# First layer of a graph network: hyperedges moved onto partitions, coefficients contracted on TensorE

## Chip, cores and metric

The kernel runs on the eight cores of one Trainium2 chip. Each core works alone on one of the eight batches; nothing is exchanged. The metric is the device time of the slowest core, in microseconds.

## The reference, cut to what matters

Four graph layers follow each other on x (1024 nodes, 64 features per core), each as x = x + layer(relu(layernorm(x))). The change is in the first layer alone:

```python
def _L0_gnn_ref(x, H, adj, nhid, W, W_ind, a_node, a_gn, a_ge, fcW, fcb, av):
    h = x @ W
    s = leaky_relu(h @ a_node, 0.2)
    alpha = softmax(where(H.T > 0, s, NEG))                  # hyperedge x node
    agg = einsum('ben,bnf->bef', alpha, h)                   # 64 hyperedges x 64 features
    beta = sigmoid((h @ a_gn)[:, None, :] + (agg @ a_ge)[:, :, None])
    all_he = beta[..., None] * h[:, None] + (1 - beta[..., None]) * agg[:, :, None]
    industry = einsum('nm,bmf->bnf', adj / deg, x @ W_ind)
    all_he, he = elu(all_he), elu(agg)                       # all_he: edge x node x feature
    se = tanh(he @ fcW + fcb) @ av
    coefs1 = softmax(where(H > 0, se[:, None, :], NEG))      # node x hyperedge
    g = einsum('bne,benf->bnf', coefs1, all_he)
    pair = stack([industry, g], axis=2)
    coefs2 = softmax(tanh(pair @ fcW + fcb) @ av)
    return einsum('bnk,bnkf->bnf', coefs2, pair)
```

The large object is all_he: 64 hyperedges x 1024 nodes x 64 features, 4.2 million values per core, each through an elu and then weighted and summed over the hyperedges. Both kernels split elu(v) into v + r + exp(-r) - 1 with r = max(-v, 0), so that the linear part is summed apart and only r + exp(-r) has to be made for every edge.

## The kernel before, in words

`layer0` writes the instructions of each engine out by hand, in one block per engine; each engine's own order is that of the text, and semaphores alone tie the engines together. There is no scheduler. Adjacency rows come in by four DMAs of 1 MB (`S_in[0]` to `S_in[3]`, two row tiles of 128 each); they serve for the masks of the second layer (`mask_of`), and, turned by TensorE (`turn_rows`) and copied out of PSUM (`untie`), for the industry product.

In the loop, two hyperedges by 64 features lie on the 128 partitions and the 1024 nodes on the free axis: 32 steps of 128x1024. In step s TensorE copies beta of the two hyperedges to their 64 rows each (`b_in`, into `ps_a` or `ps_b`); VectorE makes zc = (h - agg) * beta (`zc_step`); ScalarE makes r = relu(-zc - agg) (`relu_step`) and exp(-r) (`exp_step`); GpSimd adds the two into r; TensorE copies the coefficients of the two hyperedges to their rows (`c_in`, into `ps_d`); VectorE multiplies (`u`); and TensorE folds the two halves of the partitions with the fixed matrix `fold`, summing over all steps in `ps_c`. c_in and the fold run three steps (LAG) behind. The industry product, the degrees of the nodes and the weights of the second layer lie between these steps. beta and the coefficients are held as a high and a low float32r half (`bhl`, `chl`) for these copies.

Behind the loop the sum is combined with the linear part into g, the scores of g and industry go through TensorE and tanh, the mix is formed with features on partitions, turned back by TensorE and added to x. GpSimd then writes ones on the diagonal of the adjacency for the third layer, which uses the same tile `pairs`.

Two helpers record most matmuls of the loop: `product` (L177) for full weights of 128x128, and `each_half` (L194) for weights of 128x64 with output rows in two halves. In the names of the views "64*128" is rows by columns of the weights. A float32 matmul shows as two matmuls, each with a weight load of its own, a float32r one as one.

Of the kernel before, what the change touches and what calls it, by code (L numbers as in the profile page):

```python
# [14 lines left out]
F = 64  # L15
# [10 lines left out]
def layer0(nc, ctx, x_in, x, hx, mask, pairs, ident, fold, eps, adj, others, H, W, W_ind, a_node, a_gn, a_ge, fcW,  # L26
# [24 lines left out]
    av_rep, av_neg = sb("av_rep", [P, P]), sb("av_neg", [P, P])  # L51
    ones, sel = sb("ones", [P, P]), sb("sel", [P, PAIRS, 2, F], F32R)
    deg = sb("deg", [P, 3, NT])
    xhh, xll = sb("xhh", [P, N], F32R), sb("xll", [P, N], F32R)
    h_t, xw = sb("h_t", [P, N]), sb("xw", [P, NT, F])
    al, al_t, al_peak = sb("al", [E, N]), sb("al_t", [P, NT, E]), sb("al_peak", [E, 1])
    agg2, nagg2 = sb("agg2", [P, PAIRS]), sb("nagg2", [P, PAIRS])
    agg_d, agg_inv, age_prod = sb("agg_d", [P, 2, F]), sb("agg_inv", [P, 1]), sb("age_prod", [P, F])
    he_e, he, u_t = sb("he_e", [F, E]), sb("he", [F, E]), sb("u_t", [P, E])
    age_raw, age = sb("age_raw", [P, 1]), sb("age", [P, 1])  # L60
    beta, share, bhl, chl = sb("beta", [P, N]), sb("share", [P, N]), sb("bhl", [P, N], F32R), sb("chl", [P, N], F32R)
    lc_stat = sb("lc_stat", [P, 3, NT])
    split, sign = sb("split", [P, N]), sb("sign", [P, 1])
    hlin, ind = sb("hlin", [P, HALF]), sb("ind", [P, HALF])
    zc, ex, u = ([sb(f"{n}{i}", [P, N]) for i in range(2)] for n in ("zc", "ex", "u"))
    r = [sb(f"r{i}", [P, N]) for i in range(4)]

    squares = zc[0][:, halves[0]].rearrange("p (k f) -> p k f", f=F)
    tiles_of = lambda t: t.rearrange("p (k f) -> p k f", k=NT)
    pair = r[0][:].rearrange("p (k c f) -> p k c f", k=NT, f=F)  # L70
    c_n = r[2][:].rearrange("p (k c e) -> p k c e", k=NT, e=E)
    lc, h_rows = (tiles_of(r[3][:, c]) for c in halves)
    h_n = zc[1][:, 0:NT * (F + 1)].rearrange("p (k f) -> p k f", f=F + 1)
    scrap = other_t = beta[:]
    tg, ti = zc
    g_t, mix, res, base = (t[:, halves[0]] for t in (r[2], r[0], r[1], u[0]))
# [21 lines left out]
    with nc.Block() as block:  # L98
# [27 lines left out]
        def _(pool):  # L126
# [31 lines left out]
            for s in range(PAIRS):  # L158
                pool.wait_ge(S["ex_done"], s + 1)
                nc.gpsimd.tensor_tensor(r[s % 4][:], r[s % 4][:], ex[s % 2][:], ALU.add).then_inc(S["t_done"], 1)  # L160
# [1428 lines left out]
```

## Time and profile before

| | |
|---|---|
| median of 3 runs | 459.01 us (458.73 to 461.06) |
| profiled execution, slowest core | 459.65 us, span 457.6 us (core 2) |
| spans of the eight cores | 452.9 to 457.6 us |
| busy in the span: PE, DVE, ACT, POOL | 388.1, 314.8, 303.5, 160.0 us |
| PE instructions | 3030 weight loads, 3030 matmuls |
| the first layer's share of the span | 0 to about 146 us |

The span runs from the first to the last instruction of the slowest core; the execution's own time is a little longer. Times in the rows are microseconds from the span's start, on core 2. PE is a matmul, PEld a weight load, DVE VectorE, ACT ScalarE, POOL GpSimd, SP the engine that issues the DMAs. A row of the timeline has the start, the duration, the engine, the line, what was written from what, and how often in a row; in brackets the idle time before it and what ended that. PEclk is the granted share of TensorE's full clock.

### The profile page before, as it was taken

How to read it: one execution, taken by the hardware profiler on the slowest of the kernel's cores; microseconds unless marked ns; L12 is line 12 of the kernel's file. 1: busy time of each engine (PE TensorE's matmuls, PEld its weight loads, DVE VectorE, ACT ScalarE, POOL GpSimd, SP SyncE). 2: the span in 40 equal slices, each digit the busy share in tenths (PEclk: the TensorE clock that was granted, in tenths of full speed). 3: DMA queues.
4: the chain of work that ended last, by engine and by line, in shares of the span. 5: the costliest groups of instructions: out<-in, count | busy, mean ns of one | idle time of the engine just before them, and what ended most of it. 6: DMA issues, size and time to landing. Idle time of an engine off the chain costs nothing. (4 is left out here: it accounts for less than half of the span.)

```text
span 457.6 us, 7841 instructions; the slowest of 8 cores (452.9 to 457.6 us)
## 1 busy us (share of the span) xinstructions
PE 388.1 (85%) x3030; PEld 193.3 (42%) x3030; DVE 314.8 (69%) x571; ACT 303.5 (66%) x465; POOL 160.0 (35%) x134
## 2 busy tenths in 40 slices
PE   7566899898995788999999999999997879587683
PEld 6454334333341244444444444444442444364452
DVE  4477888999937697666666776767523855784683
ACT  5354888999843597676767685858543845964881
POOL 3200688999952164333334342424300001000000
PEclk9867799999997999999999999999999998798798
DMA  5760000000000000000000000000000000000001
GB/s 126 251 130 5 0 2 0 0 0 1 0 3 1 0 1 1 1 1 1 2 1 1 0 2 1 1 1 0 1 2 1 1 1 0 1 1 1 2 1 23
DMA packets 9316, 6.56 MB, mean 14 GB/s; under 512 B 7104, under 2 KB 8256, under 8 KB 9280
## 3 DMA queue, kind: packets, MB, share of 16 engines
q1 hardware_dynamic: 9280, 6.07, 5.2%
q8 instruction: 24, 0.39, 0.3%
q14 instruction: 12, 0.10, 0.1%
HBM read 5.81 MB, written 0.26 MB: 13 GB/s over the span
## 5 line engine op out<-in xcount | busy, mean ns | idle before, releaser
L647 DVE CUSTOM_DVE_ANT_0 l_prob<-l_ps_score,mask 128x1024 f32<-128x1024 f32 x72 | 87.9, 1223 | 52.8 <-PE l_ps_score L853 52.1
L665 POOL TENSOR_SCALAR l_prob<-l_prob,l_rowinv 128x1024 f32<-128x1024 f32 x64 | 71.6, 1119 | 113.7 <-DVE l_rowinv L661 113.6
L654 ACT ACTIVATE l_prob<-l_prob,l_negmax 128x1024 f32<-128x1024 f32 x72 | 82.8, 1150 | 18.5 <-DVE l_negmax L647 18.5
L160 POOL TENSOR_TENSOR l_r<-l_r,l_ex 128x1024 f32<-128x1024 f32 x32 | 75.9, 2388 | 36.0 <-ACT l_ex L537 35.9
L853 PE MATMUL l_ps_score<-y,xt 64*128 64x512 f32 x256 | 71.0, 631 | 1.5 <-DVE y L984 1.0
L687 ACT ACTIVATE l_pt<-l_ps_turn 128x512 f32<-128x512 f32 x72 | 43.0, 598 | 42.0 <-PE l_ps_turn L675 41.5
L675 PEld LDWEIGHTS l_ps_turn<-ident,l_prob 64*128 64x128 f32 x1152 | 46.5, 138 | 53.1 <-issue 45.4
L675 PE MATMUL l_ps_turn<-ident,l_prob 64*128 64x64 f32 x1152 | 48.8, 224 | 9.3 <-DVE l_pt L694 8.7
L702 PE MATMUL l_ps_z<-l_pt,twin 128*64 128x512 f32 x224 | 56.6, 608 | 0.0
L694 DVE COPY l_pt<-l_ps_turn 128x512 f32<-128x512 f32 x72 | 48.5, 674 | 7.8 <-PE l_ps_turn L675 7.8
L531 ACT ACTIVATE l_r<-l_zc,l_nagg 128x1024 f32<-128x1024 f32 x32 | 36.6, 1145 | 15.6 <-DVE l_zc L371 15.6
L485 DVE TENSOR_TENSOR l_u<-l_r,l_ps_d 128x1024 f32<-128x1024 f32 x32 | 39.0, 1220 | 10.8 <-PE l_ps_d L177 8.3
L853 PEld LDWEIGHTS l_ps_score<-y,xt 64*128 64x128 f32 x256 | 20.3, 186 | 41.4 <-DVE l_negmax L647 25.7
L194 PE MATMUL l_ps_c<-l_u,fold 128*64 128x512 f32 x128 | 34.1, 611 | 0.0
L537 ACT ACTIVATE l_ex<-l_r 128x1024 f32<-128x1024 f32 x32 | 33.3, 1043 | 0.0
L177 PE MATMUL l_ps_d<-l_chl,l_sel 128*128 128x512 f32 x64 | 24.3, 462 | 5.3 <-DVE l_u L485 4.3
L177 PEld LDWEIGHTS l_ps_d<-l_chl,l_sel 128*128 128x128 f32 x64 | 10.1, 196 | 32.9 <-DVE l_u L485 27.0
L1316 PE MATMUL layer_turn<-ident,layer_prob 64*128 64x64 f32 x256 | 13.7, 260 | 12.1 <-ACT layer_prob L1481 8.1
L1476 ACT ACTIVATE layer_prob<-layer_ps_d,layer_values 128x1024 f32<-128x1024 f32 x16 | 17.5, 1105 | 6.1 <-PE layer_ps_d L1305 6.1
L371 DVE SCALAR_TENSOR_TENSOR l_zc<-l_h_t,l_agg,l_ps_a 128x1024 f32<-128x1024 f32 x16 | 20.4, 1276 | 0.1
L371 DVE SCALAR_TENSOR_TENSOR l_zc<-l_h_t,l_agg,l_ps_b 128x1024 f32<-128x1024 f32 x16 | 20.4, 1275 | 0.0
L1316 PEld LDWEIGHTS layer_turn<-ident,layer_prob 64*128 64x128 f32 x256 | 11.4, 167 | 19.3 <-ACT layer_prob L1481 19.3
(303 smaller groups left out, 556.3 us busy)
## 6 DMA issues: line engine op xcount, KB each, us to landing
pairs<-in_adj_dram SPq DMA_DIRECT2D x4, 1024.0 KB, 15.2
l_ww<-in_L_gnn_Wh_dram SPq DMA_DIRECT2D x2, 256.0 KB, 16.5
x<-in_x_dram SPq DMA_DIRECT2D x1, 256.0 KB, 3.2
l_r<-in_L_gnn_H_dram SPq DMA_DIRECT2D x1, 256.0 KB, 3.6
l_wo<-in_L_gnn_W_out_dram SPq DMA_DIRECT2D x1, 256.0 KB, 15.2
out_dram<-x SPq DMA_DIRECT2D x1, 256.0 KB, 2.6
l_w_in<-in_L_gnn_W_dram SPq DMA_DIRECT2D x2, 32.0 KB, 2.7
l_fcw<-in_L_gnn_fcW_dram SPq DMA_DIRECT2D x2, 32.0 KB, 6.3
```

Source lines behind the costliest of these rows:

```text
L160: nc.gpsimd.tensor_tensor(r[s % 4][:], r[s % 4][:], ex[s % 2][:], ALU.add).then_inc(S["t_done"], 1)
L371: stt(out=zc[s % 2][:], in0=h_t[:], scalar=agg2[:, s:s + 1], in1=(ps_a, ps_b)[s % 2][:], op0=ALU.subtract, op1=ALU.mult).then_inc(S["zc_do ...
L485: tt(u[n % 2][:], r[n % 4][:], ps_d[:], ALU.mult).then_inc(S["u_done"], 1)
L531: fn(r[s % 4][:], zc[s % 2][:], ACT.Relu, bias=nagg2[:, s:s + 1], scale=-1.0).then_inc(S["r_done"], 1)
L647: self.nc.vector.tensor_tensor_reduce(out=self.prob[i % 4][:], in0=score, in1=mask, scale=-1.0, scalar=3.0e38, op0=ALU.add, op1=ALU.min, a ...
L654: self.nc.scalar.activation(self.prob[i % 4][:], self.prob[i % 4][:], ACT.Exp, bias=self.negmax[:, c], scale=-1.0, accum_out=self.rowsum[: ...
L665: self.nc.gpsimd.tensor_scalar(self.prob[i % 4][:], self.prob[i % 4][:], self.rowinv[:, i % 4:i % 4 + 1], 1.0, ALU.mult, ALU.mult).then_in ...
L675: last = self.nc.tensor.transpose(self.ps_turn[j][:, m * F:(m + 1) * F], self.prob[i % 4][rows, m * P:(m + 1) * P], ident[rows, rows])
L687: self.nc.scalar.activation(self.part(u, i, 0), self.ps_turn[0][:].rearrange("p (m n) -> p m n", n=F), ACT.Copy).then_inc(self.untied[0], 1)
L694: self.nc.vector.tensor_copy(self.part(u, i, 1), self.ps_turn[1][:].rearrange("p (m n) -> p m n", n=F))\
L702: last = self.nc.tensor.matmul(self.ps_z[q * F:(q + 1) * F, :], values[m], self.pt[u % 2][:, m, q * HALF:(q + 1) * HALF], start=(m == 0), ...
L853: last = nc.tensor.matmul(slot(u, i)[:, halves[q]], rows[part, i * P:(i + 1) * P], columns[q][part, :], start=True, stop=True)
```

## The change

The first layer alone is rewritten, with two small adjustments in the second.

- The 64 hyperedges lie on partitions, twice: the lower half of the partitions holds features 0 to 31, the upper 32 to 63. The free axis is the nodes, 512 at a time. A step f makes one feature of each half for one half of the nodes: 64 steps of 128x512. TensorE spreads one row of h to the 64 hyperedge rows of each half (`spread`, three buffers in `ps_a` and the lower half of `ps_b`); VectorE makes (h - agg) * (-beta) out of PSUM with agg as a column per partition and `nbeta` from memory (`zc_step`); GpSimd subtracts agg again and clips at 0 (r); ScalarE makes exp(-r) for two steps at once. r and exp(-r) are kept in chunks of eight steps, two chunks deep; the second buffer of each is the adjacency tile `pairs`, free by then.
- `contract` takes the coefficients of 32 nodes (64 hyperedges x 32) as weights and four features of the same 32 nodes as 128 moving columns, on eight tiles of 64x32. The 32x32 results hold what is wanted on the diagonal only. A first matmul in bfloat16 puts -1e30 off the diagonal, r and exp(-r) are added to it, and VectorE takes the maximum over each row of 32 (`take`). A call of contract does two tiles of 128 nodes; four calls do a chunk, one chunk behind the spreads.
- The industry product gives nodes on partitions, with a column of ones for the degrees (`industry`); the linear part comes from two small products (`linear`). Both, and the weights of the second layer, use the upper half of `ps_b` one after the other.
- The mix is formed by nodes, on x itself, with scores that come from matmuls with one moving column.
- Gone are the float32r splits of beta and of the coefficients, b_in, c_in, u, the fold, the relu on ScalarE, the addition on GpSimd, the degrees on ScalarE and the turning back of the result.
- Since `pairs` is overwritten, the second layer loads the adjacency again (four DMAs of 1 MB) and GpSimd writes its diagonal during the fourth head.

```diff
+            def spread(f):
+                if f >= SPREADS:
+                    after("zc_done", f - SPREADS + 1)
+                nc.tensor.matmul(spread_in[f % SPREADS], flat(sel[:, f // 2]), hhl[:, halves[f % 2]], start=True, stop=True)\
+                    .then_inc(S["spread"], 1)
+            def industry(k):
+                if k == 4:
+                    after("ind_out")
+                for m in range(NT):
+                    last = nc.tensor.matmul(groups(spare)[:, k % 4, :], adj_t[:, m, k * P:(k + 1) * P], xw[:, m, :],
+                                            start=(m == 0), stop=(m == NT - 1))
+                last.then_inc(S["ind_made"], 1)
+            def contract(j, b):
+                to = (ps_c, ps_d)[b // 2]
+                if b == 0:
...
+                    after("ex_done", STEPS * (j + 1))
+                if j >= 1 and b % 2 == 0:
+                    after("taken", 4 * (j - 1) + 2 * (b // 2) + 2)
+                for k in (2 * b, 2 * b + 1):
+                    for source in (None, r[j % 2], ex[j % 2]):
+                        for cg in range(P // BLK):
+                            n = slice(k * P + cg * BLK, k * P + (cg + 1) * BLK)
+                            for c, rows in enumerate(rows_of):
+                                first = c * HALF + k % TPH * STEPS * BLK
+                                out = to[cg * BLK:(cg + 1) * BLK, first:first + STEPS * BLK]
+                                if source is None:
+                                    nc.tensor.matmul(out, blk_one[rows], blk_off[rows].rearrange("p s n -> p (s n)"),
+                                                     start=True, stop=False)
+                                else:
+                                    part = source[rows].rearrange("p (s q) n -> p s (q n)", q=2)[:, :, n]
+                                    last = nc.tensor.matmul(out, c_e[rows, n], part, start=False,
+                                                            stop=(source is ex[j % 2]))
+                last.then_inc(S["contracted"], 1)
...
+                if 1 <= j <= 4 and i in (0, 5):
+                    industry(2 * (j - 1) + i // 5)
+                if j == 5 and i in (0, 5):
+                    linear(i // 5)
+                if i in (3, 4, 6, 7):
+                    contract(j - 1, (3, 4, 6, 7).index(i))
...
+            def zc_step(f):
+                j, i = divmod(f, CH)
+                if j >= 2 and i == 0:
+                    after("contracted", 4 * (j - 1))
+                after("spread", f + 1)
+                stt(out=r[j % 2][:, i, :], in0=spread_in[f % SPREADS], scalar=agg2[:, f // 2:f // 2 + 1],
+                    in1=nbeta[:, halves[f % 2]],
+                    op0=ALU.subtract, op1=ALU.mult).then_inc(S["zc_done"], 1)
+            def take(j, part, q):
+                after("contracted", 4 * j + 2 * part + 2)
+                src = (ps_c, ps_d)[part][:, halves[q]].rearrange("p (k s n) -> p k s n", s=STEPS, n=BLK)
+                first = q * SHARE + j * STEPS
+                nc.vector.tensor_reduce(g[:, :, part, first:first + STEPS], src, AX.X, ALU.max).then_inc(S["taken"], 1)
...
+            for f in range(F):
+                part = r[f // CH % 2][:, f % CH, :]
+                after("zc_done", f + 1)
+                nc.gpsimd.tensor_scalar(part, part, agg2[:, f // 2:f // 2 + 1], 0.0, ALU.subtract, ALU.max).then_inc(S["r_done"], 1)
...
-            mask_of(0)
-            after("hn")
...
-            for k in range(1, 3):
-                mask_of(k)
-            after("al_turned")
+            mask_of(1)
+            after("al_turned")
             nc.vector.tensor_copy(flat(al_t[:]), ps_d[:, 0:NT * E]).then_inc(S["al_out"], 1)
```

How the instructions of two engines stand now. First TensorE in the middle of the loop before, one step and the start of the next (`l_ps_d` takes the coefficients, `l_ps_a` and `l_ps_b` beta, `l_ps_c` the sums; L177 is product, L194 each_half):

```order
L177 MATMUL l_ps_d<-l_chl,l_sel 128x512 x2
L177 MATMUL l_ps_b<-l_bhl,l_sel 128x512 x2
L194 MATMUL l_ps_c<-l_u,fold 64x512 x2
L177 MATMUL l_ps_d<-l_chl,l_sel 128x512 x2
L177 MATMUL l_ps_a<-l_bhl,l_sel 128x512 x2
```

The same engine in the changed kernel, from the last of three spreads in chunk 1 (L226) over the first call of contract (L264 and L268) to the next industry block (L234):

```order
L226 MATMUL l_ps_b<-l_hhl,l_sel 128x512
L264 MATMUL l_ps_c<-l_blk_off,l_blk_one 32x128 x8
L268 MATMUL l_ps_c<-l_r,l_c_e 32x128 x8
L268 MATMUL l_ps_c<-l_ex,l_c_e 32x128 x8
L264 MATMUL l_ps_c<-l_blk_off,l_blk_one 32x128 x8
L268 MATMUL l_ps_c<-l_r,l_c_e 32x128 x8
L268 MATMUL l_ps_c<-l_ex,l_c_e 32x128 x8
L226 MATMUL l_ps_a<-l_hhl,l_sel 128x512
```

Six large matmuls per step of 1024 columns became 48 small ones per call, with single spreads between the calls.

Next VectorE ahead of the loop before, from the first mask (L361) over the copy of the turned attention (L397) to the division by the sum (L402):

```order
L361 TENSOR_SCALAR mask<-pairs 128x1024
L392 COPY l_xw<-l_ps_a 128x512
L361 TENSOR_SCALAR mask<-pairs 128x1024 x2
L397 COPY l_al_t<-l_ps_d 128x512
L356 COPY l_adj_t<-l_ps_a 128x8x128
L361 TENSOR_SCALAR mask<-pairs 128x1024
L402 RECIPROCAL l_agg_inv<-l_ps_d 128x1
```

The same place in the changed kernel (L409 is the mask, L453 the copy, L456 the low half of h, L459 the division):

```order
L409 TENSOR_SCALAR mask<-pairs 128x1024
L449 COPY l_xw<-l_ps_a 128x8x64
L409 TENSOR_SCALAR mask<-pairs 128x1024
L453 COPY l_al_t<-l_ps_d 128x512
L456 TENSOR_TENSOR l_hhl<-l_ps_b,l_hhl 64x512 x2
L459 RECIPROCAL l_agg_inv<-l_ps_d 128x1
```

The third mask, the first that needs the second DMA of the adjacency, and the copy of the first turned block stand behind the division now.

And VectorE in the loop before (zc_step L371, u L485):

```order
L371 SCALAR_TENSOR_TENSOR l_zc<-l_h_t,l_agg,l_ps_a 128x1024
L485 TENSOR_TENSOR l_u<-l_r,l_ps_d 128x1024
L371 SCALAR_TENSOR_TENSOR l_zc<-l_h_t,l_agg,l_ps_b 128x1024
L485 TENSOR_TENSOR l_u<-l_r,l_ps_d 128x1024
```

and now, at the end of chunk 1 and the beginning of chunk 2 (zc_step L420, take L429):

```order
L420 SCALAR_TENSOR_TENSOR pairs<-l_ps_a,l_agg,l_nbeta 128x512 x2
L429 TENSOR_REDUCE l_g<-l_ps_c 128x4x4
L420 SCALAR_TENSOR_TENSOR pairs<-l_ps_b,l_agg,l_nbeta 128x512
L429 TENSOR_REDUCE l_g<-l_ps_c 128x4x4
L420 SCALAR_TENSOR_TENSOR pairs<-l_ps_a,l_agg,l_nbeta 128x512
L420 SCALAR_TENSOR_TENSOR l_r<-l_ps_a,l_agg,l_nbeta 128x512
L429 TENSOR_REDUCE l_g<-l_ps_d 128x4x4
```

Every product with coefficients is gone; four reductions per eight steps stand in their place.

## Rows read from the trace of the kernel before

**Rows 1.** Stretches of the first layer: busy time of each engine, clock, DMA.

```profile
core 2: us, PE busy (x) PEld busy (x) DVE busy (x) ACT busy (x) POOL busy (x), PEclk, DMA share, GB/s
18.00:40.50 22.50, 10.78 (x159) 9.05 (x155) 14.05 (x28) 8.45 (x13) 0.80 (x2) 0.70 0.55 144
...
60.00:132.00 72.00, 66.85 (x266) 26.51 (x265) 63.72 (x57) 63.16 (x68) 65.77 (x28) 1.00 0.00 1
```

**Rows 2.** Groups from 60 to 120 us: busy, mean ns | idle before, releaser.

```profile
L160 POOL TENSOR_TENSOR l_r<-l_r,l_ex 128x1024 f32<-128x1024 f32 x24 | 57.0, 2390 | 5.7 <-ACT l_ex L537 5.6
L485 DVE TENSOR_TENSOR l_u<-l_r,l_ps_d 128x1024 f32<-128x1024 f32 x24 | 29.3, 1220 | 4.8 <-PE l_ps_d L177 3.4 <-POOL l_r L160 1.2
...
L537 ACT ACTIVATE l_ex<-l_r 128x1024 f32<-128x1024 f32 x23 | 24.0, 1043 | 0.0
...
L371 DVE SCALAR_TENSOR_TENSOR l_zc<-l_h_t,l_agg,l_ps_a 128x1024 f32<-128x1024 f32 x12 | 15.3, 1275 | 0.0
```

**Rows 3.** Timeline from the second adjacency block to the loop's first steps.

```profile
22.39 0.69 DVE L361 TENSOR_SCALAR mask<-pairs 128x1024 bf16<-128x1024 f32 x1 [5.21 <-DMA pairs<-in_adj_dram]
...
23.74 2.00 PE L194 MATMUL l_ps_d<-l_zc,l_al_t 128*64 128x65 f32 x32 [5.45 <-DVE l_al_t L397]
...
30.40 1.04 PE L187 MATMUL l_ps_a<-ident,pairs 64*128 64x64 f32 x16
...
31.50 1.03 ACT L518 ACTIVATE l_adj_t<-l_ps_a 128x1024 f32<-128x1024 f32 x1 [0.31 <-PE l_ps_a L187]
...
40.55 1.28 DVE L371 SCALAR_TENSOR_TENSOR l_zc<-l_h_t,l_agg,l_ps_a 128x1024 f32<-128x1024 f32 x1
...
41.58 1.91 PE L281 MATMUL l_ps_d<-ident,l_r 128*128 128x128 f32 x8
```

**Rows 4.** Timeline of the first layer's end.

```profile
135.85 1.08 PE L194 MATMUL l_ps_c<-l_u,fold 128*64 128x512 f32 x4
...
137.05 0.69 DVE L489 SCALAR_TENSOR_TENSOR l_r<-l_ps_c,l_hlin 128x512 f32<-128x512 f32 x1 [2.77 <-PE l_ps_c L194]
...
144.74 0.42 DVE L508 TENSOR_TENSOR x<-x,l_ps_b 128x256 f32<-128x256 f32 x1 [0.45 <-PE l_ps_b L345]
```

**Rows 5.** Timeline of the second layer's projection: matmuls on four tiles.

```profile
152.50 0.64 PE L846 MATMUL l_ps_z<-xt,l_g 64*64 64x512 f32 x1 [0.78 <-DVE xt L1012]
...
152.51 0.64 PE L846 MATMUL l_ps_z<-xt,l_g 64*64 64x512 f32 x1
...
152.51 0.64 PE L846 MATMUL l_ps_post<-xt,l_g 64*64 64x512 f32 x1
...
152.97 0.59 PE L846 MATMUL l_ps_z<-xt,l_g 64*64 64x512 f32 x1
```

**Rows 6.** PE groups to 140 us, on the page, and pieces of the timeline.

```profile
L762 PE MATMUL l_ps_a<-l_beta 128*128 128x128 f32 x16 | 2.1, 281 | 0.0
...
L312 PE MATMUL l_ps_c<-ident,l_deg 128*64 128x128 f32 x16 | 1.1, 279 | 0.0
...
L675 PE MATMUL l_ps_turn<-ident,l_prob 64*128 64x64 f32 x1152 | 48.8, 224 | 9.3 <-DVE l_pt L694 8.7
...
161.84 0.71 PE L675 MATMUL l_ps_turn<-ident,l_prob 64*128 64x64 f32 x16 [0.44 <-DVE l_pt L694]
...
114.33 0.63 PE L177 MATMUL l_ps_a<-l_bhl,l_sel 128*128 128x512 f32 x2
...
114.89 0.20 PEld L194 LDWEIGHTS l_ps_c<-l_u,fold 128*64 128x64 f32 x4 [0.37 <-issue]
```

**Rows 7.** Groups whose operations the changed kernel adds.

```profile
L665 POOL TENSOR_SCALAR l_prob<-l_prob,l_rowinv 128x1024 f32<-128x1024 f32 x64 | 71.6, 1119 | 113.7 <-DVE l_rowinv L661 113.6
...
L489 DVE SCALAR_TENSOR_TENSOR l_r<-l_ps_c,l_hlin 128x512 f32<-128x512 f32 x1 | 0.7, 691 | 2.8 <-PE l_ps_c L194 2.8
...
L439 DVE TENSOR_REDUCE l_lc_stat<-l_r 128x8 f32<-128x512 f32 x1 | 0.7, 679 | 0.0
```

**Rows 8.** DMA of PE's instructions: packets, MB, share of 16 engines.

```profile
q8 instruction: 24, 0.39, 0.3%
```

More of the change, by code:

```diff
@@ L64, in layer0 @@
[L64 to L72, printed above, removed]
@@ new lines, in _ @@
+            after("zc_done", F)
+            after("ind_f")
+            for rows, c in zip(rows_of, halves):
+                last = nc.tensor.matmul(ps_a[:, c], fcw[rows], by_f[rows], start=True, stop=True)
+            last.then_inc(S["si"], 1)
+            for b in range(TPH):
+                contract(CHUNKS - 1, b)
+            after("ti_out")
+            for k in range(NT):
+                last = nc.tensor.matmul(spare[:, k:k + 1], ti[:, k * P:(k + 1) * P], av_col[:], start=True, stop=True)
@@ new lines, in _ @@
+            for q in range(2):
+                take(CHUNKS - 2, 1, q)
+            for part in range(2):
+                for q in range(2):
+                    take(CHUNKS - 1, part, q)
+            after("glin")
+            after("taken", 4 * CHUNKS)
+            whole = lambda t: t.rearrange("p r h f -> p (r h f)")
+            stt(out=whole(g[:]), in0=whole(g[:]), scalar=-1.0, in1=whole(glin), op0=ALU.add, op1=ALU.add)\
+                .then_inc(S["g"], 1)
+            after("g")
+            after("ind")
@@ new lines, in _ @@
+            tt(diff, ind, g[:], ALU.subtract).then_inc(S["diff"], 1)
+            after("diff")
+            for q in range(2):
+                tiles = slice(TPH * q, TPH * (q + 1))
+                stt(out=x[:, tiles, :], in0=diff[:, :, q, :], scalar=0.5, in1=x[:, tiles, :], op0=ALU.mult, op1=ALU.add)\
+                    .then_inc(S["half"], 1)
+            for q in range(2):
+                tiles = slice(TPH * q, TPH * (q + 1))
+                after("half", q + 1)
+                tt(x[:, tiles, :], x[:, tiles, :], g[:, :, q, :], ALU.add).then_inc(S["half"], 1)
@@ L573, in _ @@
             fn(u_t[:], u_ps, ACT.Tanh, bias=fcb_col[:, 0:1]).then_inc(S["ut_out"], 1)
[L574 to L576 removed]
             untie(2)
+            untie(3)
             after("lcs")
@@ L1548, in build @@
         with nc.cleanup_on_exit(), ExitStack() as own:
-            layer1(nc, own, x, hx, mask, ident, fold, eps, weights1)
+            layer1(nc, own, x, hx, mask, pairs, ident, fold, eps, adj, weights1)
         with nc.cleanup_on_exit(), ExitStack() as own:
```

591 lines of the change are left out of this document (289 added, 302 removed).

## The prediction

> **What bounds the kernel now.** I read the stages first, then the groups of the first layer's loop, then the timeline of its two ends; everything that the change touches lies before 146.6 us. From 60 to 132 us all four engines are above 63 of 72 us busy and the granted clock is 1.00 [rows 1]: a loop in balance, with 28 POOL additions in 72 us, so 2.57 us for a step. POOL's addition takes 2.39 us of it, DVE's two operations 1.22 and 1.28, together 2.50 [rows 2]. Whichever of the two is late sets the step, and PE, which shows 66.85 us busy there, waits for DVE. So the loop cannot get faster unless work leaves POOL and DVE together. Ahead of the loop there is more: from 18 to 40.5 us no engine is busy for more than 14.05 of 22.5 us at a clock of 0.70 [rows 1]. DVE stands at a mask that waits for the second block of the adjacency (22.39 us); the sums over the members come behind it, at 23.74, and the first loop step starts at 40.55 [rows 3]. Behind the loop the last fold starts at 135.85, the combination on DVE at 137.05, and the layer's output is complete at 144.74 + 0.42 = 145.16 [rows 4].
>
> **What the change does to the elementwise work.** The hyperedges now lie on partitions, features and nodes on the free axis; 64 steps of 512 columns replace 32 of 1024, eight steps to a chunk.
> DVE keeps one operation per step; with one 128x512 operand from PSUM it takes 0.69 us [rows 7], and the product with the coefficients goes. Added are four reductions by maximum per chunk; a reduction of 512 columns to 8 took 0.68 us [rows 7]. A chunk is 8 x 0.69 + 4 x 0.68 = 8.2 us. POOL adds no more but subtracts and clips, a tensor_scalar with a column operand: 1.12 us for 1024 columns in the second layer [rows 7], 0.6 for 512; the other end is half the tensor_tensor of [rows 2], 1.2. A chunk is 4.8 to 9.6 us. ACT loses the relu and keeps four exponentials, 4 x 1.04 = 4.2 us [rows 2]. In four steps' time of the old loop (10.3 us) the same share of the work is done, so by these three engines alone the loop would gain.
>
> **What it puts on PE.** The old loop's fold by a fixed matrix becomes a real contraction: for every 128 nodes 8 bf16 matmuls set the off-diagonal to a large negative number, and 2 x 8 float32 matmuls of 64 rows by 32 columns, 128 moving columns each, add the two terms. A float32 matmul is two instructions (in rows 5 the same four matmuls appear twice), so 40 pairs of weight load and matmul for a tile of nodes, 80 for one call of contract, 32 calls: 2560 pairs. The trace has no 64x32 matmul, so I bound one call. Low end: eight tiles work at once. Two column tiles side by side gave 16 matmuls of 128 columns in 1.1 us with 0.28 for the last [rows 6], (1.1 - 0.28)/7.5 = 0.109 us per matmul and tile; each of the eight tiles then has 2 x (4 x 0.109 + about 0.06) = 1.0 us. High end: the densest long stream, 16 pairs in 0.71 us with 0.22 for one [rows 6], is 0.033 us a pair, 2.6 us a call. Four tiles of 64x64 (three of their rows stand there) begin their first passes between 152.50 and 152.51 and their second passes at 152.97 [rows 5]: four work at once, and eight starts at that spacing still fit into 0.109 us. That row is the nearest, the low end nearly holds: I take 1.15 us, 36.8 us for 32 calls.
> Those rows are also where a rule of the Trainium skill speaks against the change: "TensorE: Matmul & The Clock Gate", section "Wait — 56ns, not 53.3ns?", says that matmuls never start closer than about 25 ns however few columns they have. Taken for pairs of all tiles together this would make 2.0 us of a call; rows 5, with four starts inside about 0.01 us, do not bear it out for different tiles. The same page of the Trainium skill, section "Part 3: Packing small matmuls — row/col tiling", itself expects tiles to start about 4 ns apart, by which a call is the low end.
>
> **The other PE work of a chunk.** Eight spreads: two in a row are 0.63 us, the second 0.23 behind the first, so 1.9; eight changes between full and tiled matmuls at about 0.15 (the weights behind the spreads load 0.1 us after the columns have gone through, [rows 6]) make it 3.1. The industry product moves from two column tiles to full 128x128 weights: 16 pairs for a block of nodes at (2.1 - 0.28)/15 = 0.12 [rows 6], 1.85 us, two blocks in each of chunks 1 to 4. Chunks 1 to 4: 3.1 + 3.7 + 4 x 1.15 = 11.4 us. Chunk 5 has the linear terms (32 short pairs, about 2.0): 9.7. Chunk 6 turns and half squares the next layer's weights (1.9): 9.6. Chunk 7: 9.1. Each is above DVE's 8.2 and mostly above POOL's upper end, so PE sets the loop; the queues of the other engines lie beside it. The extra products on POOL in chunk 1 (two of 64x1024, 2.39 each) are hidden by the same margin: 4.8 + 4.8 against 11.4, and without it they would cost their excess once.
>
> **The start.** The mask of the second block moves behind the sums, so nothing waits for the DMA until its rows are turned, at 22.39 as now. From there: turn 1.04, the attention of the edges with a second turn about 2 more, logits 0.7: the first step can run at 25.5 instead of 40.55, because the splits of beta and of the coefficients are gone and the turns of later blocks go between the first steps. Chunk 0 then hangs on ACT: five copies of turned blocks (1.03), two exponentials and a half, the copy of the coefficients [rows 2, 3], 9 us, held up by the logits' three DVE steps and by turning the coefficients, 1.91 at the low clock [rows 3]: coefficients at 36.5, exponentials to 38.6, with the first industry block the first contraction at 40.0. DVE's four late masks stand among the first steps and are covered by ACT.
>
> **The sum.** From 40.0: the rest of chunk 1, four calls 4.6, four spreads 1.5, one industry block 1.85, and 2 us because PE comes from a clock of 0.70 [rows 1]: 50.0. Chunks 2 to 4, 34.2: 84.2. Chunks 5 to 7, 28.4: 112.6. The score matmuls and the last four calls, 1.1 + 4.6: 118.3. Behind them two reductions, the combination, turning, a copy, the score, two tanh, sixteen small matmuls, and eight short DVE operations: 1.45 + 0.75 + 0.75 + 0.75 + 1.2 + 1.35 + 1.1 + 2.6 = 10 us (now 145.16 - 135.85 = 9.3): 128.3, against 145.16. That is 16.9 us less. The second layer's reload of the adjacency and eight diagonal writes on POOL have room (POOL idles 113.7 us for its norm there, [rows 7]), so nothing is given back. The profiled execution took 459.65 us around a span of 457.6; 459.65 - 16.9 = 442.8, and the median of the runs shown is 0.6 lower: 442.
>
> **The rivals.** The point from which it is slower is 1.15 + 16.9/32 = 1.68 us for a call.
> Only four tiles at once: if PE looks no further ahead than the four of rows 5, a tile of nodes needs 32/4 x 0.109 + 8/4 x 0.06 = 0.99, a call 2.0: + 27, 469. For it: no row shows more than four. Against: the starts of rows 5 are not spaced like a limit. 0.12.
> Pairs one behind the other as in the densest stream, 2.6 a call: + 46, 488. For it: no long stream is denser. Against: that stream has two tiles alone, each busy. Chance 0.07. By the 25 ns of the Trainium skill's page named above it would be 469.
> A call between the bounds, 1.5, because weight loads of 32 columns or the bf16 pass hold the tiles: + 11, 453. 0.12.
> The change doesn't do what it says, since PE waits for its instructions: now 24 packets carry 0.39 MB for 3030 loads and 3030 matmuls, 64 bytes each, about 16 KB a packet at 0.9 us (0.3% of 16 x 457.6, shared by 24) [rows 8]; the calls' 5120 instructions are 20 more packets, 18 us if none overlaps: 460. For it: nothing now asks for them so densely, 20 in 75 us against 24 in the whole run. Against: 2.5 packets, 2.3 us, serve a chunk of 11 us. 0.05.
> PE stays at the lower of its two clock levels, 1.2 GHz, where it stands in good part from 18 to 60 us: all PE work about doubled, over 510. Against: it was granted 1.00 once the loop ran. 0.03.
>
> **How the numbers follow.** The forecast, 0.61, has its own range of 434 (1.0 us a call, and 3 us sooner at the start) to 452. Up to 472 the range takes in the middle case, the late instructions and about half of the four tiles; above it some 0.16 is left, below 434 some 0.03. Within 0.5% is 456.7 to 461.3, about what a measurement tells from no change. Faster: the forecast and most of the middle case, 0.71. Same: late instructions, 0.05. Slower: four tiles, the dense stream, the clock and the tails, 0.24.
>
> **What would show it.** In the changed profile: about 2560 more PE matmuls of 64*32, the calls 1.0 to 1.3 us apart from first to last matmul with eight starts inside 0.1 us; the first step of DVE near 25.5 and the first contraction near 40; DVE waiting for PE's spreads in every chunk, with PE's chunk near 11.4 and then 9.5; the layer's output near 128. Wrong would be a call above 1.7 us, PE waiting for POOL's clip or ACT's exponentials, a granted clock below 1.00 in the loop, or a second layer that starts later behind its DMA.

## The result, and the profile after

The changed kernel takes 509.89 us (median of 4 runs, 509.14 to 511.14) where the kernel before takes 459.96, run beside it: 1.1089 times as long, 95% interval 1.1046 to 1.1132. Now and then an execution runs slower on one die (one of the five of the shared clip below, 483.4 us beside 468.8 to 472.2); ratios and intervals leave such executions out. The forecast was 442 us, the range 434 to 472: wrong in sign, and by 68 us.

On core 2, the slowest in both profiles, the first layer's output is complete at 192.66 us where it was at 145.16 [rows 4]: 47.5 us. The layers behind it need 315.5 us there against 312.5; on core 0 it is 312.4 against 312.0, so nearly all is lost in the first layer. Its stages after, which answer to [rows 1]:

```profile
core 2: us, PE busy (x) PEld busy (x) DVE busy (x) ACT busy (x) POOL busy (x), PEclk, DMA share, GB/s
60.00:80.00 20.00, 11.54 (x347) 8.57 (x346) 6.89 (x11) 5.59 (x6) 20.00 (x11) 0.83 0.01 2
80.00:100.00 20.00, 15.80 (x380) 12.70 (x379) 12.22 (x18) 5.87 (x7) 20.00 (x11) 0.90 0.01 3
...
120.00:140.00 20.00, 10.57 (x273) 7.82 (x267) 7.55 (x11) 5.20 (x7) 19.96 (x12) 0.75 0.01 2
```

The loop in balance is gone: POOL alone is busy all the time, 20.00 of 20 us from 40 to 120, DVE a third to three fifths of it and ACT little more than a quarter. The groups from 60 to 140 us say with what, and who waits:

```profile
L170 POOL TENSOR_SCALAR l_r<-l_r,l_agg 128x512 f32<-128x512 f32 x20 | 39.5, 1985 | 0.0
...
L572 ACT ACTIVATE pairs<-pairs 128x1024 f32<-128x1024 f32 x11 | 11.6, 1057 | 34.5 <-POOL pairs L170 34.5
```

The clip takes 1.985 us for 512 columns; 0.6 was taken for it, 1.2 was the upper bound. Eight make a chunk of 15.9 us, above everything that PE has in one, and from first call to first call the chunks 2 to 4 do take 15.9, 15.6 and 15.8 us. ACT waits for the clip, and PE for ACT's exponentials, as at the first call of chunk 2:

```profile
68.73 0.31 PE L264 MATMUL l_ps_c<-l_blk_off,l_blk_one 64*32 64x128 bf16 x8 [7.67 <-ACT pairs L572]
```

PE waiting for POOL's clip was among the signs of being wrong that the prediction had named.

The call of contract itself, where PE has what it needs:

```profile
90.50 0.25 PE L264 MATMUL l_ps_d<-l_blk_off,l_blk_one 64*32 64x128 bf16 x8
...
90.57 0.41 PE L268 MATMUL l_ps_d<-l_r,l_c_e 64*32 64x128 f32 x16
...
90.79 0.42 PE L268 MATMUL l_ps_d<-l_ex,l_c_e 64*32 64x128 f32 x16
...
91.00 0.26 PE L264 MATMUL l_ps_d<-l_blk_off,l_blk_one 64*32 64x128 bf16 x8
```

One tile of nodes, 40 matmuls on eight tiles, takes 0.50 us to the start of the next, a whole call 1.35 from its first start to its last end, at the higher clock. So the matmul of a form that the trace did not hold was sized well, and the elementwise operation whose name it did hold was not.

### The profile page after: what moved, and what is told of

The parts are those of the page before. It is cut to its first block and busy times, and to the rows that moved or that the text cites. A ratio compares the mean times of both kernels' runs of the same rounds, so it can differ in the third digit from the quotient of the medians.

```text
span 508.2 us, 12755 instructions; the slowest of 8 cores (504.6 to 508.2 us)
## 1 busy us (share of the span) xinstructions
PE 415.9 (82%) x5530; PEld 244.1 (48%) x5530; DVE 298.0 (59%) x590; ACT 264.8 (52%) x423; POOL 218.0 (43%) x173
## 5 line engine op out<-in xcount | busy, mean ns | idle before, releaser
L170 POOL TENSOR_SCALAR l_r<-l_r,l_agg 128x512 f32<-128x512 f32 x32 | 63.7, 2005 | 5.7 <-DVE l_r L420 5.6
L170 POOL TENSOR_SCALAR pairs<-pairs,l_agg 128x512 f32<-128x512 f32 x32 | 63.2, 1987 | 3.2 <-DVE pairs L420 3.1
L572 ACT ACTIVATE pairs<-pairs 128x1024 f32<-128x1024 f32 x16 | 16.9, 1057 | 54.0 <-POOL pairs L170 54.0
L572 ACT ACTIVATE l_ex<-l_r 128x1024 f32<-128x1024 f32 x16 | 16.9, 1058 | 41.4 <-POOL l_r L170 41.4
L420 DVE SCALAR_TENSOR_TENSOR l_r<-l_ps_a,l_agg,l_nbeta 128x512 f32<-128x512 f32 x22 | 16.3, 746 | 24.4 <-PE l_ps_a L226 24.4
L420 DVE SCALAR_TENSOR_TENSOR pairs<-l_ps_a,l_agg,l_nbeta 128x512 f32<-128x512 f32 x21 | 15.5, 746 | 19.5 <-PE l_ps_a L226 19.5
L226 PE MATMUL l_ps_a<-l_hhl,l_sel 128*128 128x512 f32 x43 | 23.0, 558 | 0.0
L264 PE MATMUL l_ps_c<-l_blk_off,l_blk_one 64*32 64x128 bf16 x256 | 9.7, 268 | 16.0 <-ACT pairs L572 11.4
L1586 POOL TENSOR_TENSOR x<-x,l_bias 128x512 f32<-128x512 f32 x1 | 1.3, 1265 | 48.4 <-DVE hx L1224 48.4
L743 PEld LDWEIGHTS l_ps_z<-l_pt,twin 128*64 128x64 f32 x224 | 13.0, 135 | 14.9 <-issue 12.6
```

The source lines that it names most:

```text
L170: nc.gpsimd.tensor_scalar(part, part, agg2[:, f // 2:f // 2 + 1], 0.0, ALU.subtract, ALU.max).then_inc(S["r_done"], 1)
L226: nc.tensor.matmul(spread_in[f % SPREADS], flat(sel[:, f // 2]), hhl[:, halves[f % 2]], start=True, stop=True)\
L420: stt(out=r[j % 2][:, i, :], in0=spread_in[f % SPREADS], scalar=agg2[:, f // 2:f // 2 + 1], in1=nbeta[:, halves[f % 2]], op0=ALU.subtract, ...
L572: fn(ex[j % 2][:, 2 * i:2 * i + 2, :], r[j % 2][:, 2 * i:2 * i + 2, :], ACT.Exp, scale=-1.0)\
L743: last = self.nc.tensor.matmul(self.ps_z[q * F:(q + 1) * F, :], values[m], self.pt[u % 2][:, m, q * HALF:(q + 1) * HALF], start=(m == 0), ...
```

## The experiments

**The same instruction with other functions.** POOL's clip in sixteen pairs of ALU functions, one per step in turn:

```diff
-                nc.gpsimd.tensor_scalar(part, part, agg2[:, f // 2:f // 2 + 1], 0.0, ALU.subtract, ALU.max).then_inc(S["r_done"], 1)
+                col = agg2[:, f // 2:f // 2 + 1]
+                if f % 16 == 0:
+                    nc.gpsimd.tensor_scalar(part, part, col, 0.0, ALU.subtract, ALU.max).then_inc(S["r_done"], 1)
...
+                elif f % 16 == 15:
+                    nc.gpsimd.tensor_scalar(part, part, 1.0, 1.0, ALU.mult, ALU.mult).then_inc(S["r_done"], 1)
```

> In the changed kernel POOL's clip of 128x512 takes 1.99 us and fills POOL from 40 to 140 us. Here each of sixteen consecutive steps uses another pair of ALU functions in that same instruction (same tiles, same place, each pair four times, each on its own line); the values of r are then not those of the reference. Theory A, the pair of functions sets the price: mult with mult by a column costs about 0.6 us (half of the 1.12 us that the 128x1024 norm takes, which is mult with mult), subtract with max stays at 2.0, and mult alone is slow too, 1.9 us, because before held one such instruction of 128 columns at 0.53 us. Theory B, POOL is held up by VectorE and ScalarE at work on the same memory: all sixteen at 1.9 to 2.1 us. Theory C, the operand that is a column per partition is dear: 0.6 us for the four forms with constants alone, 2.0 us for all with a column.

One execution, 488.6 us. POOL's groups, by line (L172 subtract then max, L182 add then mult, L184 mult then mult, L186 mult then add, L190 subtract alone, L192 mult alone, all with a column; L198 and L202 with constants, subtract then max and mult then mult):

```profile
L172 POOL TENSOR_SCALAR l_r<-l_r,l_agg 128x512 f32<-128x512 f32 x4 | 8.0, 2007 | 5.8 <-DVE l_r L452 5.8
...
L198 POOL TENSOR_SCALAR pairs<-pairs 128x512 f32<-128x512 f32 x4 | 7.7, 1930 | 1.3 <-DVE pairs L452 1.3
...
L190 POOL TENSOR_SCALAR pairs<-pairs,l_agg 128x512 f32<-128x512 f32 x4 | 6.3, 1570 | 1.8 <-DVE pairs L452 1.7
L192 POOL TENSOR_SCALAR pairs<-pairs,l_agg 128x512 f32<-128x512 f32 x4 | 6.3, 1570 | 0.0
...
L186 POOL TENSOR_SCALAR l_r<-l_r,l_agg 128x512 f32<-128x512 f32 x4 | 3.7, 933 | 0.9 <-DVE l_r L452 0.9
L184 POOL TENSOR_SCALAR l_r<-l_r,l_agg 128x512 f32<-128x512 f32 x4 | 2.8, 695 | 0.6 <-DVE l_r L452 0.6
L182 POOL TENSOR_SCALAR l_r<-l_r,l_agg 128x512 f32<-128x512 f32 x4 | 2.8, 694 | 0.1
...
L202 POOL TENSOR_SCALAR pairs<-pairs 128x512 f32<-128x512 f32 x4 | 2.5, 618 | 0.0
```

Theory A: the functions set the price. Mult or add followed by mult is 0.69 us (0.62 with constants), mult followed by add 0.93, one function alone 1.5 to 1.6, and every other pair, whether with subtract or with max and in either place, 1.93 to 2.07. A column in place of the constants costs 0.08. B and C fall.

**Only the functions.** `ALU.subtract, ALU.max` with 0.0 becomes `ALU.mult, ALU.mult` with 1.0 in all 64 steps.

> Only the two ALU functions of POOL's instruction change, from subtract and max to mult and mult by the constant 1; the clip is thereby left out. Theory A: POOL's instruction falls from 1.99 to about 0.6 us, and the time falls by 45 to 55 us, to 455 to 465. Theories B and C: it stays at 1.9 to 2.1 us and the time at 505 to 512. If PE's contraction is the bound behind it: POOL at 0.6, the time above 480.

One execution, 470.67 us, 39.2 less than the 509.89 of the changed kernel; the kernel before, run beside it, took 461.05. The answers on core 4, the slowest:

```profile
L170 POOL TENSOR_SCALAR pairs<-pairs,l_agg 128x512 f32<-128x512 f32 x32 | 21.9, 690 | 25.0 <-DVE pairs L420 25.0
```

```profile
60.00:80.00 20.00, 19.34 (x583) 15.45 (x590) 12.87 (x21) 6.62 (x7) 8.25 (x12) 1.00 0.02 4
80.00:100.00 20.00, 19.53 (x610) 15.42 (x590) 13.86 (x23) 8.23 (x10) 10.60 (x15) 0.93 0.02 4
```

POOL waits for DVE now, PE is busy 19.3 to 19.5 of 20 us, and the chunks 1 to 4, from first call to first call, are 11.3, 12.4, 11.6 and 11.6 us: the 11.4 of the forecast. The clip is 39 us of the miss. The gain came out 6 us below the least that was expected of it, and 470.7 is not 442: something more is wrong.

**The clip on ScalarE.** The whole computation again, with the clip as a relu on ACT:

```diff
+                fn(part, part, ACT.Relu, bias=nagg2[:, s:s + 1]).then_inc(S["r_done"], 1)
...
+                if s in EARLY:
+                    relu_step(s + 1)
+                after("r_done", s + 1)
                 fn(ex[j % 2][:, 2 * i:2 * i + 2, :], r[j % 2][:, 2 * i:2 * i + 2, :], ACT.Exp, scale=-1.0)\
                     .then_inc(S["ex_done"], 1)
```

> The clip moves from POOL to ScalarE, a relu of 128x1024 with the negated aggregate as bias, ahead of each exponential; POOL keeps its few products alone. If POOL's clip is the whole miss of the forecast: ScalarE has 8 x 1.05 = 8.4 us a chunk, VectorE 8 x 0.75 + 4 x 0.68 = 8.7, PE 9.1 to 11.4, so PE sets the loop and the time is 442 us. If other terms were missed as well, as the trace of the changed kernel suggests (first step at 29.9 in place of 25.5, a chunk of PE with industry near 12.2, an end of 14 us in place of 10): first layer's output at 140 to 146 us, 453 to 460 us. If the contraction on PE is what really holds the loop: above 480 us.

497.8 us, 1.0834 of before (1.0783 to 1.0884), above all that was expected with POOL freed; but PE's contraction is not what held it. The timeline at the turn of a chunk:

```profile
95.15 1.15 ACT L572 ACTIVATE l_r<-l_r,l_nagg 128x1024 f32<-128x1024 f32 x1 [1.63 <-DVE l_r L420]
...
96.20 1.04 ACT L584 ACTIVATE pairs<-pairs 128x1024 f32<-128x1024 f32 x1
...
97.30 0.31 PE L264 MATMUL l_ps_c<-l_blk_off,l_blk_one 64*32 64x128 bf16 x8 [2.51 <-ACT pairs L584]
```

L584 is the last exponential of the old chunk, for which the contraction waits; the edit had put the relu of the next chunk's first steps ahead of it, and that one waits for spreads which PE makes only at the turn. The order inside ACT's queue was the fault, so this run says nothing on the clip's place. It was made again with each relu directly ahead of its own exponential, and with the copies of the next experiment:

> The clip on ScalarE as in the first such run (497.8 us), but each relu directly ahead of its own exponential and no longer one ahead, and the copies out of PSUM one place earlier. Theory: the first such run lost its gain by that order, since the last exponential of a chunk stood behind a relu that needs the next chunk's first two steps, so PE had 5.4 us without a call ahead of each chunk; now 3 us, and the time falls to 468 to 478. Rival: ScalarE's 8.8 us a chunk are too much beside PE whatever the order: above 485.

One execution, 471.48 us, as expected: ACT is a good place for the clip. This run changes two things at once, the order and the copies. If the copies are worth here the 7 us that the next experiment measures in another kernel, 19 of the 26 hung on the order of relu and exponential; that share is a subtraction, not measured alone.

**The copies out of PSUM one place earlier.** From the kernel with mult and mult:

```diff
-                    if s in (24, 25):
-                        weights.untie(act, spare, w_turned, s - 24)
+                    if s in (23, 24):
+                        weights.untie(act, spare, w_turned, s - 23)
                     if s == 26:
                         weights.keep(act, spare, 0)
-                    if s == 28:
+                    if s == 27:
                         weights.keep(act, spare, 1)
```

(and the first copy of the linear terms behind step 19 in place of 20).

> The kernel with mult and mult on POOL (the clip left out) took 470.7 us, its first layer's output at 156.2 us; chunks 1 to 4 there are 11.3 to 12.4 us as forecast, chunks 5 to 7 take 17.3, 15.1 and 13.0 where 9.7, 9.6 and 9.1 were forecast, with 6.4 and 6.6 us without a call of contract ahead of chunks 6 and 7. Here ScalarE copies the turned and squared weights and the linear terms out of PSUM one place earlier among its exponentials, and nothing else changes. Theory D: PE stands there behind copies that stand behind exponentials which need PE's next spreads; the two gaps fall to 2 to 4 us, the time by 5 to 10, to 460 to 466. Rival E: the gaps are the way of the last step of a chunk through VectorE, POOL and ScalarE, and the slow clock behind it: gaps of 5 to 7 us, 469 to 472.

One execution, 463.83 us, 6.8 less: theory D. What it removed stands in the timeline without it:

```profile
102.49 0.60 PE L798 MATMUL l_ps_b<-ident,l_ww 128*128 128x128 f32 x4
...
105.64 1.06 ACT L572 ACTIVATE l_ex<-l_r 128x1024 f32<-128x1024 f32 x1 [2.04 <-POOL l_r L170]
106.61 0.58 ACT L803 ACTIVATE l_adj_t<-l_ps_b 128x512 f32<-128x512 f32 x1
107.33 0.91 PE L798 MATMUL l_ps_b<-ident,l_ww 128*128 128x128 f32 x4 [3.78 <-ACT l_adj_t L803]
```

PE has turned the first half of the weights at 103.1, makes two spreads and then waits 3.78 us for ACT to clear the bank; the copy stands behind an exponential that needs two steps of the new chunk. With the copy ahead of that exponential the same wait is 0.32 us:

```profile
105.36 0.60 ACT L803 ACTIVATE l_adj_t<-l_ps_b 128x512 f32<-128x512 f32 x1 [0.32 <-PE l_ps_b L798]
...
106.10 0.63 PE L798 MATMUL l_ps_b<-ident,l_ww 128*128 128x128 f32 x4 [0.32 <-ACT l_adj_t L803]
```

**Half of the tiles.** From the kernel with mult and mult, `for c, rows in enumerate(rows_of)` in contract becomes `enumerate(rows_of[:1])`: four tiles, 40 pairs a call.

> From the kernel with mult and mult on POOL (470.7 us); contract does only the lower half of the features, 40 pairs of weight load and matmul on four tiles a call in place of 80 on eight (the upper half of the result is left out). A call took 1.35 us there from its first start to its last end. If the cycle of each tile sets a call (eight at work at once): still 1.2 to 1.35, the time within 4 us. If the issue of the pairs one behind another sets it (80 pairs at 16 ns): 0.7 to 0.8, and 10 to 20 us less.

A call takes 1.17 us where it took 1.35 with twice the pairs: each tile's own cycle sets it, eight are at work at once, and pairs are not issued one behind another. The starts of a call in the changed kernel's trace say the same: the first eight of the call at 55.09 us lie 0, 3, 7, 10, 13, 17, 20 and 23 ns from the first. The time was expected within 4 us, and the one execution gave 482.4, longer by 11.7 with less to do:

```profile
core 1: us, PE busy (x) PEld busy (x) DVE busy (x) ACT busy (x) POOL busy (x), PEclk, DMA share, GB/s
60.00:80.00 20.00, 20.00 (x384) 16.14 (x377) 15.70 (x24) 7.92 (x9) 10.61 (x16) 1.00 0.01 3
80.00:100.00 20.00, 20.00 (x247) 14.58 (x246) 10.15 (x17) 6.22 (x8) 7.56 (x11) 0.63 0.01 2
100.00:120.00 20.00, 17.03 (x201) 11.74 (x204) 8.67 (x13) 5.68 (x7) 7.69 (x10) 0.50 0.00 1
```

The granted clock goes from 1.00 to 0.50, the lower level of 1.2 GHz, in the middle of a stretch in which PE shows 20.00 of 20 us busy, and on this core it stays there to 170 us; calls take 2.11 us from then on. The calls on four tiles alone did not bring it down: on all eight cores it is 1.00 through sixteen of them, from 43 us at the latest, and falls between 84.4 and 87.1 us, 1.3 to 2.7 us after PE has begun the linear terms' small products (64x64 weights, 65 columns or 1). With eight tiles and mult and mult it falls in the loop as well, first at 90 to 107 us, but for at most 7 us at a time, where here the first fall lasts 17 us or more. Whether the tiles or those products bring it down no run separates.

**The clip shared.** The whole computation: of the four units of 128x1024 in a chunk POOL clips the first, ACT the second and third, DVE the fourth.

```diff
+    OWNER = ('pool', 'act', 'act', 'dve')
...
+            for s in (2, 3, *(4 * j + i for j in range(1, CHUNKS) for i in (1, 0, 2, 3))):
                 exp_step(s)
```

> The whole computation, with the clip shared: of the four units of 128x1024 of a chunk POOL clips the first (about 3.9 us, beside 11 us of PE), ScalarE the second and third (1.15 each), VectorE the fourth (0.7), the copies one place earlier as in the run before, and ScalarE takes the second unit's exponential ahead of the first's. By theories A and D, PE sets the loop again and the time is that of the kernel with mult and mult and early copies, 458 to 466, on a level with the kernel before. If the way of a chunk's last step through the engines is what PE waits for (as with the clip on ScalarE alone, 497.8 with 5.4 us ahead of each chunk): 475 to 490.

471.2 us, 1.0258 of before (1.0214 to 1.0302): 5 us above what was expected, 38.7 below the changed kernel. The first call comes at 47.66 us in place of 44.69, and 4.4 us later on the average of the eight cores. ACT has two relus in chunk 0 too, but what its last exponential there waits for is DVE's clip, which stands behind a mask that takes 2.86 us in place of 0.68 beside a product on POOL:

```profile
42.23 2.78 POOL L183 TENSOR_TENSOR l_cb<-l_c_e,l_nbeta 64x1024 f32<-64x1024 f32 x1 [6.95 <-ACT l_c_e L641]
...
42.70 2.86 DVE L418 TENSOR_SCALAR mask<-pairs 128x1024 bf16<-128x1024 f32 x1
...
45.48 0.74 DVE L426 TENSOR_SCALAR l_r<-l_r,l_agg 128x1024 f32<-128x1024 f32 x1
...
46.25 1.06 ACT L592 ACTIVATE l_ex<-l_r 128x1024 f32<-128x1024 f32 x1 [1.98 <-DVE l_r L426]
```

On all eight cores this mask takes 2.85 or 2.86 us and ends 0.55 us behind the product; no run moved it. Besides, the slowest core needed 316.9 us behind the first layer, where the run with early copies had 312.5; no run here settles why cores differ there.

**The masks alone, in the kernel before.** `mask_of(2)`, `mask_of(3)` and `untie(0)` move from ahead of the division by the sums to behind the age of the edges.

> One small part of the change alone, in the kernel before: VectorE makes the masks of the third and fourth row tile, which need the second block of the adjacency, and copies the first turned block, behind the aggregate and the attention's row of each edge; until now they stood ahead, and VectorE waited there for the DMA until 22.39 us with the turned attention ready at 17.8. Theory: the start hangs on that wait; the sums over the members run at 19 in place of 23.74, the first step at 36 to 38 in place of 40.55, the time falls by 2.5 to 4.5 us, to about 455. Rival: the turns of the later blocks, which need the same DMA and ps_a, hold the first step anyway: first step at 40 to 41, no difference.

458.22 us, 0.9976 of before (0.9949 to 1.0002): no difference that can be told, and at most 0.5%. On the slowest core of that run (core 3):

```profile
21.70 1.15 PE L194 MATMUL l_ps_d<-l_zc,l_al_t 128*64 128x65 f32 x32 [0.28 <-DVE l_al_t L396]
...
24.89 1.28 DVE L361 TENSOR_SCALAR mask<-pairs 128x1024 bf16<-128x1024 f32 x2
...
38.56 1.28 DVE L371 SCALAR_TENSOR_TENSOR l_zc<-l_h_t,l_agg,l_ps_a 128x1024 f32<-128x1024 f32 x1
```

The sums wait for no DMA, and the first step still starts at 38.56 (36.3 on the average of the eight cores, where it was 37.6). The wait of 5.21 us in [rows 3] was core 2's own; on core 0 of the execution that [rows 3] come from, the same mask stands so:

```profile
20.32 0.69 DVE L361 TENSOR_SCALAR mask<-pairs 128x1024 bf16<-128x1024 f32 x1 [0.54 <-DMA pairs<-in_adj_dram]
...
37.48 1.28 DVE L371 SCALAR_TENSOR_TENSOR l_zc<-l_h_t,l_agg,l_ps_a 128x1024 f32<-128x1024 f32 x1
```

Over the eight cores before, the third mask starts at 18.28 to 22.39 us and the first step at 35.20 to 40.55; core 2 is the latest of all in both.

**The selectors.** The shared clip, with POOL's two casts where they were before:

```diff
+            select(0)
             pool.wait_ge(S["w_in"], 4 * 16)
             nc.gpsimd.tensor_copy(a_rep[:], cols[:].unsqueeze(2).broadcast_to([F, 2, P])).then_inc(S["rep"], 1)
-            for c in range(2):
-                nc.gpsimd.tensor_copy(sel[:, :, c, :], fold[:, c * SHARE:(c + 1) * SHARE].unsqueeze(2)
-                                      .broadcast_to([P, SHARE, F])).then_inc(S["selectors"], 1)
+            pool.wait_ge(S["w_lo"], 1)
+            select(1)
```

> The shared clip (471.2 us), and POOL makes the two halves of the selector for the spreads where the kernel before made them: the first ahead of the copy of the attention vectors, the second once VectorE has made the low half of the weights. In the changed kernel both casts (1.89 us each) run back to back from 5.9 to 9.9 us, and VectorE's mask of the members, 128x512, begun at 6.9 to 8.0 us, takes 2.1 to 3.8 us on all eight cores where it took 0.43 before; the norm of the first layer stands behind it. Theory F: VectorE's operation waits for the end of POOL's cast; now 0.43 us again, the first step at 28 us in place of 30, the time 1.5 to 2.5 us less, 469. Rival: the mask itself is dearer in its new place (another tile as input): it stays above 2 us and the time at 471.

468.48 us, 1.0194 of before (1.0132 to 1.0255), 2.7 less than with the casts together. The times of the two overlap (465.2 to 470.5 here, 468.8 to 472.2 there), so the trace has to show it. First the changed kernel, then this run:

```profile
6.27 3.73 POOL L157 CAST l_sel<-fold 128x2048 fp32r<-128x2048 f32 x2
...
8.02 2.26 DVE L413 TENSOR_SCALAR l_mask_rows<-l_h_rows 128x512 f32<-128x512 f32 x1 [2.00 <-DMA l_h_rows<-in_L_gnn_H_dram]
```

```profile
3.00 1.89 POOL L159 CAST l_sel<-fold 128x2048 fp32r<-128x2048 f32 x1
...
8.14 0.43 DVE L425 TENSOR_SCALAR l_mask_rows<-l_h_rows 128x512 f32<-128x512 f32 x1 [1.35 <-DMA l_h_rows<-in_L_gnn_H_dram]
...
27.63 0.75 DVE L437 SCALAR_TENSOR_TENSOR l_r<-l_ps_a,l_agg,l_nbeta 128x512 f32<-128x512 f32 x1
```

Theory F: DVE's mask, issued beside a cast, ends 0.28 us behind the end of POOL's second one, on all eight cores; alone it takes 0.43. The first step starts at 27.63 on this core (24.4 to 28.5 over all) in place of 29.62 (29.1 to 30.6) with the shared clip and the casts together. The Trainium skill, "SBUF — State Buffer", section "SBUF: two separate sides", has an exclusive lock between GpSimd's operations and some of VectorE's, held for a whole instruction. The rows agree in that the mask ends behind a cast; that it also waits for the second cast, which on six of the eight cores of the changed kernel began after it, is more than the section says. No kernel made here with the new layout computes the whole and beats the one before.

## Why the prediction was wrong

By the stages of its own sum, each from the slowest core of a run (us; the runs of the last two columns leave the clip out):

| stage | forecast | changed | mult and mult | and copies early |
|---|---|---|---|---|
| first contraction starts | 40.0 | 48.41 | 44.42 | 44.69 |
| rest of chunk 1 | 10.0 | 9.7 | 8.5 | 8.5 |
| chunks 2 to 4 | 34.2 | 53.0 | 35.3 | 35.4 |
| chunks 5 to 7 | 28.4 | 54.5 | 44.0 | 37.7 |
| score matmuls and last calls | 5.7 | 14.2 | 11.4 | 10.5 |
| end | 10.0 | 12.8 | 12.8 | 12.8 |
| first layer's output | 128.3 | 192.66 | 156.31 | 149.59 |

**What bounded the loop before** was read rightly, and so was the rule drawn from it, that work has to leave POOL and DVE together. The failed step is the next: "POOL adds no more but subtracts and clips, a tensor_scalar with a column operand". The bounds of 4.8 to 9.6 us a chunk came from rows of the same operation name and from a tensor_tensor; it was 15.9. The name was the same, the functions were not: [rows 7] is mult and mult. Before held one tensor_scalar of POOL with other functions, a mult alone, which the prediction does not use (L156; L1520 is mult and mult on one column, and gives what an instruction costs by itself):

```profile
L1520 POOL TENSOR_SCALAR layer_negmax<-layer_peak 128x1 f32<-128x1 f32 x8 | 1.5, 190 | 25.7 <-DVE layer_peak L1378 25.7
...
L156 POOL TENSOR_SCALAR l_av_neg<-l_av_col 128x128 f32<-128x128 f32 x1 | 0.5, 532 | 0.0
```

From one column to 128 that is (532 - 190)/127 = 2.7 ns a column, 1.57 us for 512 with the 0.19 added: what the first experiment measured for mult alone. With it as the upper end, a chunk of POOL would have been 12.6 us, above PE's 11.4, and the case that POOL keeps the loop would have stood among the rivals; none had it. As an upper end it would still have been short of the 15.9: no row of before has the pair itself.

**The contraction on PE** was right in its mechanism and nearly in size: 1.15 us forecast, 1.35 measured, its last matmul starting 1.08 us behind the first. The rivals of four tiles (2.0) and of pairs one behind another (2.6) fall with the half-tile run, although their times were nearer. The Trainium skill's 25 ns between starts ("TensorE: Matmul & The Clock Gate", section "Wait — 56ns, not 53.3ns?") does not hold across tiles: starts lie 3 to 4 ns apart, as the same page's Part 3 has it.

**"The queues of the other engines lie beside it"** failed in chunks 5 to 7: 6.3 us went once ACT's copies stood one place earlier. What is left there, 9.3 us above the forecast, has several parts. The granted clock is 0.77 from 91 to 106 us in that run, and two calls at the lower level take 2.27 and 2.16 us in place of 1.35; holes inside calls, of which the next paragraph tells, make 3.3 us; and 2.4 and 2.9 us pass without a call ahead of chunks 6 and 7. No run separates these. For chunk 7 the forecast also has 9.1 us where the terms named for it, spreads and calls, add up to 7.7.

**That PE's instructions are there in time** was the reason to put their loading at nothing in the sum ("2.5 packets, 2.3 us, serve a chunk of 11 us"). The 20 packets more came as forecast, 44 where [rows 8] has 24, but not all of their time is hidden. Inside calls PE stands still with no wait shown, here in the run with early copies, at a granted clock of 1.00:

```profile
94.38 0.28 PE L268 MATMUL l_ps_c<-l_ex,l_c_e 64*32 64x128 f32 x2
...
95.40 0.44 PE L268 MATMUL l_ps_c<-l_ex,l_c_e 64*32 64x128 f32 x11 [0.75 <-issue]
```

A packet of 16 KB of the instruction queue ends at 94.1 us there, 1.3 us ahead of the restart. Eight of the runs have calls of 80 pairs with the whole contraction; over all their cores, 272 such holes of more than 0.25 us between two starts stand in the calls, and every one ends 1.2 to 1.6 us behind a packet. With half the pairs a call (34 packets) there is none. So PE waits there for its instructions, as far as traces can tell; no run changes the loading alone. The holes inside calls add up to 3.5 us on core 2 of the changed kernel, 3.5 on core 4 with mult and mult and 7.3 with early copies, 2.8 of these in the last four calls.

**The start** failed twice. It was read from the core whose DMA came last, so 15 us were expected from 40.55 to 25.5 (its own terms, with the logits, add up to 26.1) where the eight cores together, from 37.6 to 29.8 on average, gained 7.8; and POOL's casts, whose new place the program shows, were not followed to DVE, about 2 us. The masks, the part of it that was argued most, are worth nothing that can be told from the spread when they move alone.

**The end** is 2.8 us longer than summed: the sixteen small matmuls of the last score, taken with 1.1 us, took 3.57, with a granted clock of 0.54 from 180 to 194 us:

```profile
186.73 3.57 PE L398 MATMUL l_ps_b<-l_av_col,pairs 128*128 128x1 f32 x16 [0.77 <-ACT pairs L649]
```

Right was the second layer's reload, which gave nothing back (236.2 us from the first layer's output to the last layer's first turn on core 0, before and after). The rival of the lower clock forecast over 510 and would have had the time, but not the cause: with POOL out of the way the clock is 1.00 from 60 to 80 us and the time 470.7.

So the clip is 39 us of the 68 between forecast and result, the copies 7, the casts 2 to 3 (measured in the kernel with the shared clip, and not clear of the spread in time); some 20 are the sum's other terms, start, PE's instructions, clock and end, each a little short. Even with the clip priced rightly and put elsewhere the kernel would have been slower than before, by 2% as measured.

## What to carry to other kernels

Price an elementwise operation by its functions and not by its name: look for a row of the same engine with the same pair, and where there is none, measure the pair first; the dearest row of that name is a better upper end than the nearest, but here it too was short, 1.57 us against 1.99. Where a large engine takes over a loop, follow at each turn of a chunk what stands ahead of the instruction it waits for in the other queues; a relu ahead of the exponential that was waited for cost about 19 us here, by subtraction. Read a start on all cores before it enters a sum: here the slowest core had the latest DMA of the eight. And where thousands of small matmuls are added, look for holes that no wait explains, and for instruction packets beside them.

## What the hardware showed that was not expected

- GpSimd's tensor_scalar on 128x512 float32: 0.62 to 0.69 us for add or mult followed by mult, 0.93 for mult followed by add, 1.49 to 1.57 for one function alone, 1.93 to 2.07 for all other pairs tried. A second function that changes nothing, mult by 1, makes a mult faster by 0.87 us.
- VectorE's 128x512 mask, 0.43 us alone, took 2.1 to 3.8 us on all eight cores beside GpSimd's casts, and ended 0.28 us behind the second one on each; its 128x1024 mask, 0.68 alone, took 2.85 beside a GpSimd product.
- In calls of 80 small matmuls TensorE stood still for up to 2.2 us with no wait shown; all 272 such holes end 1.2 to 1.6 us behind a packet of the instruction queue.
- With four tiles in place of eight the granted clock fell to 0.50 on all eight cores in a stretch where PE shows no idle time, soon after the linear terms' small products began, and the kernel with less work took 11.7 us longer.
